# Decoding the 4-bit codes as seven bfloat16 pieces summed by TensorE, with a new instruction order

### Which function is being tuned?

```
FP4_VALUES = [0, 0.5, 1, 1.5, 2, 3, 4, 6, -0, -0.5, -1, -1.5, -2, -3, -4, -6]
h = einsum('blv,dv->bld', x, Win) + bin
h = scan over 4 layers (layernorm, silu, long convolution, layernorm, 64 -> 256 -> 64)
y = einsum(layernorm(h), Wout) + bout           # 512 wide, then a norm
w = FP4_VALUES[weight_q] * weight_scales        # 512 x 512, a scale for 16 codes
y = y @ w.T                                     # then a norm
layer 1: attention (32 heads, 8 of keys), gated MLP;  layer 2: attention, experts;
layer 3: attention, RMS norm, gated MLP 1792 wide
```

### What does the change do?

The codes are decoded in four parts of 512 columns. ScalarE makes seven bfloat16 pieces of a part (one scaled copy, six relus with a scale and a bias), TensorE adds them up in one bank with seven matmuls against plus or minus the identity, and VectorE multiplies the bank by the scales. The codes and the scales have separate semaphores, and the pieces wait only for the codes. The clock's model in the scheduler, the rule for `busy` matmuls, the assumed arrival of the codes and the whole `SHIFTS` table are replaced. The table with its some 300 entries is left out below.

```diff
-CODES = 8
+CODES = 4
+PIECES = ((0.5, 0.0, 1), (0.5, -2.0, 1), (1.0, -6.0, 1), (8.0, -56.0, -1), (5.5, -44.0, 1), (0.5, -6.0, -1), (1.0, -14.0, -1))
...
-BUSY_BANK, BUSY_NS, MARGIN = 5, 223, 270
+BUSY_BANK, BUSY_NS, MARGINS = 5, 223, (0, 300)
...
-        return [("ACT", "sign", k, 705), ("POOL", "signed", k, 740), ("DVE", "mag", k, 334), ("ACT", "steps", k, 801),
-                ("DVE", "offset", k, 335), ("DVE", "stepped", k, 334), ("DVE", "decode", k, 337)]
+        return [item for i in range(len(PIECES)) for item in (("ACT", "piece", k + (i,), 568 if i else 477), ("PE", "codesum", k + (i,), 222))
+                ] + [("DVE", "decode", k, 610)]
...
-    if name == "sign":
-        return [("codes_in", ()), ("mod", (min(n // 2, NL - 2), 0))]
+    if name == "piece":
+        return [("codes_in", ())]
...
-    TICK, BUSY = 10240 / 3, 3060 / 2.4 * 1.08
+    BIN, WINDOW, LEAST, SPREAD = 1280 / 3, 8, 1500, 250
...
-        ended = {("load_proj", (1,)): 40000, ("load_rope", (1,)): 36000, ("codes_in", ()): 26800, ("win_in", ()): 8800,
+        ended = {("load_proj", (1,)): 40000, ("load_rope", (1,)): 36000, ("codes_in", ()): 21000, ("scales_in", ()): 26800, ("win_in", ()): 8800,
...
-                while clock.ends(free["PE"], BUSY_NS) + MARGIN <= begin:
+                while free["PE"] + BUSY_NS / clock.rate(int(free["PE"] / clock.BIN + 1e-9)) + clock.margin(free["PE"]) <= begin:
...
-            load("fp4", (codes, ins["fp4_codes"]))
+            load("codes", (codes, ins["fp4_codes"]))
             for c in range(DC):
-                load("fp4", (scl4[:, c * D:(c + 1) * D],
+                load("scales", (scl4[:, c * D:(c + 1) * D],
...
+            def add_piece(part, i):
+                pe.wait_ge(made["piece"], counted("piece", part, i))
+                pe.wait_ge(made["eyes"], counted("eyes"))
+                if i == 0:
+                    bank_for("codesum", part)
+                mm = pe.matmul(bank_of("codesum", part), eyes[:, 0 if PIECES[i][2] > 0 else 1], slots[len(PIECES) * part + i],
+                               start=(i == 0), stop=(i == len(PIECES) - 1))
...
+            def piece(part, i):
+                if part == 0 and i == 0:
+                    act.wait_ge(weights["codes"], 16)
+                    act.wait_ge(made["tab_c"], counted("tab_c"))
+                scale = PIECES[i][0]
+                to, of, bias = slots[len(PIECES) * part + i], codes[:, code_columns(part)], steps_at[:, i:i + 1]
+                if i == 0:
+                    act.activation(to, of, ACT.Copy, scale=scale).then_inc(made["piece"], 1)
+                else:
+                    act.activation(to, of, ACT.Relu, bias=bias, scale=scale).then_inc(made["piece"], 1)
...
             def decode(part):
                 cols = code_columns(part)
-                m = dq2[:, cols]
-                dve.wait_ge(made["stepped"], counted("stepped", part))
-                dve.wait_ge(made["signed"], counted("signed", part))
-                dve.scalar_tensor_tensor(wq.rearrange("p c n -> p (c n)")[:, cols], m, 0.5, scl4[:, cols], ALU.mult, ALU.mult
-                                         ).then_inc(made["decode"], 1)
+                dve.wait_ge(made["codesum_full"], counted("codesum_full", part))
+                dve.wait_ge(weights["scales"], 64)
+                dve.tensor_tensor(wq.rearrange("p c n -> p (c n)")[:, cols], bank_of("codesum", part), scl4[:, cols], ALU.mult).then_inc(made["decode"], 1)
...
-                for l in range(NL):
-                    last = dve.tensor_scalar(sel2[:, l, :], e2[:], -1.0 / 64, lw[:, l, 4:5], ALU.add, ALU.mult)
-                last.then_inc(made["sel"], 1)
+                then(dve.tensor_scalar(e2[:], e2[:], -1.0 / 64, None, ALU.add))
+                dve.tensor_tensor(sel2, e2[:].unsqueeze(1).broadcast_to((P, NL, 64)), lw[:, :, 4:5].broadcast_to((P, NL, 64)), ALU.mult
+                                  ).then_inc(made["sel"], 1)
```

More of the change, by code:

```diff
@@ L60 @@
 NO_BANK = ("inh", "hm", "hd")
-FRONT = ("tabs", "inx", "inh", "th", "hm", "f", "hd")
+FRONT = ("tabs", "inx", "inh", "codesum", "th", "hm", "f", "hd")
 AHEAD = FRONT + ("last", "qx", "qm")
@@ L146, in arrived @@
 def arrived():
-    items = [("centre_in",), ("tab", 0), ("sel",)]
+    items = [("centre_in",), ("eyes",), ("tab", 0), ("sel",)]
     for b in range(NB):
@@ L290 @@
 BY_BATCH = ("turn", "scan", "hq", "hs", "hr", "hx", "th", "ut", "mod", "hm", "f", "ft", "hd")
-OWN = ("offset", "stepped", "least", "first_part", "left", "second_part", "inverse", "spread", "turned", "gated", "gate_done", "turn", "scan",
+OWN = ("least", "first_part", "left", "second_part", "inverse", "spread", "turned", "gated", "gate_done", "turn", "scan",
        "sums", "squares", "moments", "outer", "cosine")
@@ L296 @@
 BY_TAG = ("summed", "moments", "sums", "squares", "stats", "rstd", "xn", "nx", "resid", "xt")
-HELD_BY = {"inx": "inx", "th": "ut", "f": "ft", "qx": "qx", "qm": "y16", "max": "negmax", "exp": "probs", "shift": "sh",
+HELD_BY = {"inx": "inx", "codesum": "decode", "th": "ut", "f": "ft", "qx": "qx", "qm": "y16", "max": "negmax", "exp": "probs", "shift": "sh",
            "pv": "mix", "x3": "x3", "gu3": "h3", "turn3": "ht3", "xt": "xt", "proj": "cosine", "tabs": "rotations",
@@ L411, in pieces @@
     if kind in ("sel", "begin", "half_bias", "centre_in"):
-        return [("DVE", kind, (), {"sel": 650, "begin": 600, "half_bias": 77, "centre_in": 920}[kind])]
+        return [("DVE", kind, (), {"sel": 450, "begin": 600, "half_bias": 77, "centre_in": 920}[kind])]
     if kind == "centre_out":
         return [("DVE", kind, k, 790)]
+    if kind == "eyes":
+        return [("ACT", "eyes", (), 330)]
     if kind == "decode":
-        return [("ACT", "sign", k, 705), ("POOL", "signed", k, 740), ("DVE", "mag", k, 334), ("ACT", "steps", k, 801),
-                ("DVE", "offset", k, 335), ("DVE", "stepped", k, 334), ("DVE", "decode", k, 337)]
+        return [item for i in range(len(PIECES)) for item in (("ACT", "piece", k + (i,), 568 if i else 477), ("PE", "codesum", k + (i,), 222))
+                ] + [("DVE", "decode", k, 610)]
     if kind == "y":
@@ L457 @@
 LAG = {"PE": 56, "DVE": 36, "ACT": 38, "POOL": 78, "SP": 60}
-SHARED = ("outer", "turn", "scan", "mod", "mag", "offset", "stepped", "decode", "rope", "rest", "ctn", "sums", "squares", "stats",
+SHARED = ("outer", "turn", "scan", "mod", "rope", "rest", "ctn", "sums", "squares", "stats",
           "first_part", "left", "second_part", "split", "spread", "xn", "xs", "fxn", "gate_done", "gated", "pick")
@@ L538, in order_of @@
         return [("win_in", ())]
+    if name == "eyes":
+        return []
     if name in ("sel", "centre_out"):
@@ L559, in order_of @@
         return [("qm_full", k)] + ([("summed", ("q",) + before)] if n else [("inh_full", (NB - 1,))])
-    if name == "sign":
-        return [("codes_in", ()), ("mod", (min(n // 2, NL - 2), 0))]
[L562 to L567, removed]
+    if name == "piece":
+        return [("codes_in", ())]
+    if name == "codesum":
+        return [("piece", k), ("eyes", ())]
     if name == "decode":
-        return [("stepped", k), ("signed", k)]
+        return [("codesum_full", k), ("scales_in", ())]
     if name == "max":
@@ L754, in signals @@
             return [("vproj_full", k[:1])] if k[1] == TJ - 1 else []
+        if name == "codesum":
+            return [("codesum_full", k[:1])] if k[1] == len(PIECES) - 1 else []
         if name in ("proj", "gate", "up", "gu3"):
@@ L760, in signals, with activity, rate @@
     return [(name, k)]
-ACTIVE = {"max": 0.75, "exp": 0.75, "inh": 0.55, "hm": 0.55, "hd": 0.55, "pv": 0.8}
+ACTIVE = {"max": 0.75, "exp": 0.77, "inh": 0.5, "hm": 0.5, "hd": 0.5}
 class Clock:
-    TICK, BUSY = 10240 / 3, 3060 / 2.4 * 1.08
+    BIN, WINDOW, LEAST, SPREAD = 1280 / 3, 8, 1500, 250
     def __init__(self):
[L772 to L778, removed]
+        self.work, self.rates = {}, {}
+    def activity(self, last):
+        return sum(self.work.get(k, 0) for k in range(last - self.WINDOW + 1, last + 1))
+    def rate(self, at):
+        if at not in self.rates:
+            cold = sum(min(max((self.LEAST + self.SPREAD - self.activity(at - 1 - back)) / (2 * self.SPREAD), 0), 1)
+                       for back in range(0, self.WINDOW, 2))
+            self.rates[at] = 1 - cold / self.WINDOW
+        return self.rates[at]
     def run(self, begin, ns, rows):
@@ L782, in run @@
         while ns > 0:
-            tick = int(at / self.TICK + 1e-9)
-            rate = 1 if self.work.get(tick - 1, 0) >= self.BUSY else 0.5
-            done = min(ns, ((tick + 1) * self.TICK - at) * rate)
+            tick = int(at / self.BIN + 1e-9)
+            rate = self.rate(tick)
+            done = min(ns, ((tick + 1) * self.BIN - at) * rate)
             self.work[tick] = self.work.get(tick, 0) + done * rows
@@ new lines, in margin @@
+    def margin(self, begin):
```

(156 more changed lines are left out.)

88 lines of the change are left out of this document (removed), and 29 rows, old and new, of the table SHIFTS.

### What did one profiled run look like?

One profiled execution on the slowest core, in us unless ns is written; L12 is line 12 of the kernel. 1 busy time (PEld: TensorE's weight loads), 2 busy tenths in 40 slices (PEclk: granted clock), 3 DMA queues, 4 the chain that ended last, 5 costly groups with the idle time before them and its releaser, 6 DMA issues.

```text
span 557.2 us, 11266 instructions; the slowest of 8 cores (549.5 to 557.2 us)
## 1 busy us (share of the span) xinstructions
PE 513.6 (92%) x3951; PEld 343.0 (62%) x3952; DVE 383.2 (69%) x1137; ACT 315.7 (57%) x677; POOL 131.9 (24%) x194
## 2 busy tenths in 40 slices
PE   5889869988889999999989999999999999999995
PEld 5788756776455576478676555646657465644442
DVE  6978835569899971564589999867798878242121
ACT  4277624767788565335458776654467995522110
POOL 2134311462252040124024421422302010000000
PEclk9989997999899999999999999999999999999998
DMA  5940091267325003006576104006564240000000
GB/s 162 239 145 13 20 319 59 76 162 203 94 61 172 4 6 130 0 2 191 168 228 178 56 24 151 1 3 190 117 233 104 51 143 3 2 1 0 0 1 38
DMA packets 57689, 52.23 MB, mean 94 GB/s; under 512 B 17698, under 2 KB 47778, under 8 KB 57506
## 3 DMA queue, kind: packets, MB, share of 16 engines
q1 hardware_dynamic: 57634, 51.52, 31.2%
HBM read 40.52 MB, written 10.75 MB: 92 GB/s over the span
## 4 chain that ended last, share of the span: by engine, by line
PE 57%; DVE 13%; issue 9%; DMA 9%; ACT 6%; SPq 3%; POOL 2%; POOLq 0%; DVEq 0%; ACTq 0%
PE ps L1707 9%; PE ps L1815 9%; PE ps L1684 7%; PE ps L1718 4%; PE ps L1766 4%; DVE peaks L2467 3%; DMA bias_ys<-in_ffn_by 3%; DMA big<-in_fp_scales 3%; PE ps L1740 3%; PE ps L1775 3%; SPq L1374 2%; PE ps L1657 2%; PE ps L1830 2%; DMA scr_q<-qp 2%; PE ps L1555 2%
## 5 line engine op out<-in xcount | busy, mean ns | idle before, releaser
L2467 DVE TENSOR_REDUCE peaks<-ps 128x4 f32<-128x512 f32 (+2 forms) x208 | 135.2, 679 | 13.0 <-PE ps L1653 5.8
L2005 ACT ACTIVATE area<-ps 128x512 f32<-128x512 f32 x208 | 111.9, 614 | 28.3 <-PE ps L1684 26.4
L1684 PE MATMUL ps<-qt,kt 99*128 99x128 bf16 (+1 forms) x576 | 70.3, 244 | 3.6 <-ACT area L2005 2.7
L2235 POOL TENSOR_SCALAR_AFFINE_SELECT area<-area 128x512 f32<-128x512 f32 x64 | 40.5, 645 | 97.7 <-ACT area L2005 97.6
L1707 PE MATMUL ps<-area,vs 128*32 128x128 f32 (+1 forms) x1152 | 63.1, 330 | 0.3 <-ACT area L2005 0.3
L1684 PEld LDWEIGHTS ps<-qt,kt 99*128 99x128 bf16 x576 | 43.2, 98 | 31.3 <-ACT area L2005 10.4
L1837 PE MATMUL ps<-ident 128*128 128x128 f32 x358 | 52.5, 289 | 5.0 <-DMA ident<-in_ident 5.0
L1837 PEld LDWEIGHTS ps<-ident 128*128 128x128 f32 x358 | 47.3, 202 | 5.5 <-DMA ident<-in_ident 5.0
L1988 ACT ACTIVATE ps<-cbf 128x512 f32<-128x512 bf16 x64 | 38.5, 607 | 16.9 <-DVE peaks L2467 14.3
L1740 PE MATMUL ps<-xt,wp 128*128 128x256 f32 x176 | 42.9, 385 | 0.4 <-ACT xt L2023 0.2
L1707 PEld LDWEIGHTS ps<-area,vs 128*32 128x32 f32 x1152 | 27.9, 109 | 22.4 <-issue 8.5
(11 more groups left out here) (265 smaller groups left out, 957.5 us busy)
## 6 DMA issues: line engine op xcount, KB each, us to landing
qt<-scr_q SPq DMA_DIRECT2D x16, 384.0 KB, 3.7
big<-in_ffn_gu SPq DMA_DIRECT2D x10, 512.0 KB, 9.0
wp<-in_attn_w SPq DMA_DIRECT2D x3, 1536.0 KB, 9.9
big<-in_ffn_w SPq DMA_DIRECT2D x1, 3072.0 KB, 13.1
wd<-in_attn_w SPq DMA_DIRECT2D x3, 1024.0 KB, 5.7
scr_q<-qp SPq DMA_DIRECT2D x16, 192.0 KB, 2.4
kt<-scr_k SPq DMA_DIRECT2D x6, 384.0 KB, 4.0
scr_q<-qp SPq DMA_DIRECT2D x16, 128.0 KB, 2.6
```

What stands on the lines that cost most here:

```text
L1684: mm = pe.matmul(bank[:, at:at + width(n) - lo], kt[0:SROWS, attn_of(n) % 2, g % 8, key * P:(key + 1) * P], qt[0:SROWS, p % QSLOTS, GQ * ( ...
L2005: act.activation(probs[:, at * 512:(at + 1) * 512], bank_of("exp", g, i), ACT.Exp, scale=1.0 / 16 if attn_of(g // 8) == 1 else 0.25).then_ ...
L2235: pool.affine_select(block_, block_, [[0, GQ], [1, P]], ALU.is_ge, zero, base=0, channel_multiplier=-1).then_inc(made["cut"], 1)
L2467: dve.tensor_reduce(to, blocks, AX.X, ALU.max, negate=True).then_inc(made["negmax"], 1)
```

### How long did it take before?

| | before |
|---|---|
| time, median of 3 | 560.99 us |
| the profiled execution: its own time | 558.91 us |
| its span on the slowest core | 557.2 us |
| TensorE busy | 513.6 us (92%), of it 358 `busy` matmuls (line 1837) 52.5 us |
| VectorE busy | 383.2 us (69%) |
| ScalarE busy | 315.7 us (57%) |
| GpSimd busy | 131.9 us (24%) |
| mean granted clock, eight cores | 0.983 to 0.992 |

### What did the forecast say?

TensorE is over 90% busy from about 110 us, so the gain must come in the front, from short dependent steps. Half of the decode's 7 us plus the 4.0 us stall, rest zero: 553.5 us, 545 to 561 in 8 of 10.

### What happened to the run time?

The edit hardly moved the run time (-0.35%).

The changed kernel takes 558.51 us (median of 14 runs), the kernel before 560.51 us (14 runs). The ratio is 0.9965, 95% interval 0.9948 to 0.9981: 2.0 us faster, where 7.5 were forecast. The profiled execution took 558.95 us, its span on the slowest core is 557.2 us.

The account below looks back on a forecast made before the run.

Parts of the forecast that it names:

- the 4.0 us stall: Near 66 us, VectorE idles waiting for the next weights, held back by the decode; forecast to go, 4.0 us.
- The other term: Decode operations between 43 and 67 us hold about 7 us of the chain; half of that forecast as gain.
- the new order: Instruction order of the rest, where TensorE is full; its effect counted as zero, within 3 us.
- The strongest case against: 28 pieces delay ScalarE's layer steps, new padding rule drops the clock in front or attention; 5 us beyond all gain, 566 us.

### Why the forecast of a gain was right and its size wrong

**The main cause.** The change took 11.8 us of work off VectorE and let the fetch of the next layer's weights start 17 us earlier (49.5 against 66.4 us as the mean of the eight cores), and yet made the kernel only 2.0 us faster (558.51 us, ratio 0.9965), because one small VectorE operation that waits for those weights moved forward with them. It stands in the middle of the state-space layers, at 62.7 instead of 80.0 us, and waits there for 2.3 us as the mean of the cores, up to 3.6 us. With this one operation placed behind the layers, and nothing else moved, the changed kernel took 555.31 us, 0.9874 of the kernel before (0.9836 to 0.9912).

**The step that failed** was the one that said that the 4.0 us stall goes, as the weights' transfer starts earlier. The transfer did start earlier, 52.3 instead of 67.1 us on the slowest cores. But a wait lasts from where the waiting operation stands in its queue to the landing. The transfer took 11.9 to 15.0 us on the cores of either kernel, and in both the scheduler's order put the operation 1 to 4 us short of its end. Its table (`MOVES` and `LANDING` in either program) counts 9.5 us for the move and 0.9 us for the landing. The mean wait was 2.5 us before and 2.3 us after: it did not go, it moved. The Trainium skill, "PSUM — Partial Sum Buffer", section "Engine vs sequencer instructions", states that the queues of ScalarE, VectorE and GpSimd are strictly first in, first out. The trace agrees: a scan of 0.74 us with all its operands ready stood behind the wait and started 0.08 us after the waiting operation.

**The price of the stall was near the mark, as a price of removing it.** 4.0 us were put in, the wait of one core; the kernel before with only this operation placed later gained 3.7 us (ratio 0.9934, 0.9907 to 0.9961), the changed kernel about 5 us, which its interval does not set apart from 3.7. That it is more than the mean wait may come from the clock, which was not priced by itself. In the middle of the layers the stall leaves TensorE without work: on one core of the changed kernel it was busy for 2.50 of 5 us, idle for 2.91 us in one piece, and then its granted clock was 0.51 of full speed over 7 us, nearly all of it at 1.2 GHz. Five of the eight cores lost the clock behind the wait, and six in the kernel before. With the wait gone no core of either kernel lost it there. The Trainium skill, "TensorE: Matmul & The Clock Gate", section "What's actually happening", says that the clock is gated by how busy TensorE has been and shows two states, 1.2 and 2.4 GHz. The trace of the changed kernel agrees: the clock has these two levels and no other. That does not hold for every run: in the changed kernel with the operation moved and 24 of its 28 ScalarE pieces left out as well, two cores stood at a granted clock of 0.81 for over 100 us.

**The other term, about half of the 7 us that the decode held of the chain, was near the mark, perhaps by luck.** The half was a choice and not worked out. Without the wait the layers end at 72.2 us against 75.5 before, 3.3 us for a forecast of 3.5. With the wait in place it showed as 0.3 us. These are means of one execution each, good to about 1.5 us. How much of the 3.3 us is the decode and how much the new order stays open: with the old decode cut to a copy the layers ended 2.0 us earlier, but padding matmuls that the order still held then took 20% of the chain, so the cut kernel gives only a lower bound. No run put the new decode into the old order, or the old decode into the new one.

**ScalarE.** It was forecast to gain nothing and to start the decode about 5 us earlier. Measured were 18.5 us of pieces by their recorded durations for about 15 before, and a start 4 us earlier. It was busy for 14 of 14 us, and still it was not what kept the gain small: with 24 of its 28 pieces left out the kernel took 557.08 us, 0.9921 of before (0.9895 to 0.9946), 0.4 points better.

**After the front** the new order was counted as zero within 3 us, and nothing clear of zero was found: 436.7 us from the first attention scores on against 435.6, where kernels with the old order spread over 435.3 to 437.7. The strongest case against, a loss of clock through the new padding rule, did not come. The clock was lost at the stall, as in the kernel before, and that loss went away with the stall.

The sum that was forecast, 3.5 + 4.0 = 7.5 us, is what the changed kernel gives with the wait out of the way, 7.1 us; a half of that, 3.7 us, the kernel before gave by the same move. Without the wait in either, the change is worth 0.9874 / 0.9934 = 0.994, 3.4 us; the intervals of the two ratios leave this open from about 1 to 6 us. Of the two terms, then, the one of the decode was there and the one of the stall was not.

### What carries over to other kernels?

When a change makes a transfer start earlier, look for where the operation that waits for it stands in its engine's queue: the wait moves with the operation, and holds all behind it, however small it is. Place a wait that nobody needs soon behind the work that is urgent, and not where a model says that the data should have landed: here the model counted about 10 us for a transfer that took 11.9 to 15.0. An engine that is busy without a gap need not be the limit; take its work away and look. And where idle time is filled with a fixed number of padding instructions, a kernel with work left out tells too little of that work's price, since the padding takes its place on the chain.

### What did the runs show of the hardware?

- A single wait of VectorE of 3.25 us left TensorE idle for 2.91 us in one piece, and then came a granted clock of 0.51 over 7 us. In the changed kernel all five cores whose VectorE waited 2.0 us or longer lost the clock, the three with 1.6 us or less kept it. In the kernel before the six with 1.7 us or more lost it, the two with 0.9 and 1.5 us kept it.
- The same transfer of 3 MB with its two biases took 11.9 us on the fastest core and 14.3 us on the slowest, in the same execution, and the wait for it differed by 2.6 us between cores. The four cores with the longest waits also ended last (553.1 to 557.2 us against 547.1 to 548.4). The wait is not all of that: with it taken out the cores still ended between 545.0 and 555.6 us.
- ScalarE's relu from int32 to bfloat16 over 128 x 512 is recorded with a mean of 719 ns, but six in a row take 3.68 us on the chain, 0.61 us each. Recorded durations of such rows overlap, and their sum is more than the time they take in sequence.
